# A four-layer transformer stack on one core: probabilities in four and eight slots, with a new order table

### Which function is being tuned?

```python
qkv = x @ W_qkv
q, k, v = jnp.split(qkv, 3, axis=-1)          # 16 heads of 64
attn = jnp.einsum('bhqd,bkhd->bhqk', q, k) * scale
attn = jax.nn.softmax(attn, axis=-1)
out = jnp.einsum('bhqk,bhkd->bhqd', attn, v).reshape(Bq, Tq, INNER)
return out @ W_out + b_out
```

### Which lines change?

The ring `pt` has four slots in layer 0 (three before) and eight in layers 2 and 3 (seven before). The tile grows by one slot; the query and key weights of layer 0, which lie in the late slots until the late layers begin, move up by one. The strings of `ORDER` are new for all four engines: the same number of steps of each stream, in another order. The start of each is shown.

```diff
-PT_RING = 3
+PT_RING = 4
 STACK_ROWS = 9 * DH
...
 ORDER = dict(
     PE=(
-        "8L S L 5S 2L 11S 6L 3S 2L T S T 2P S 6L 2P S T 2L S P T S P 6L S T 2P S 2L T 2P 3S T S 2P 4S T S 2P 2S 2P 2S L S "
-        "4L S T S 2L S T S 2P 6L S 2P T S 3L S T 3L S 2L 2P S K T S 2P 2K 3S 2L T S K 2P 2K 2S 3K 2S T S 2K 2P 2K 2S 2K S "
-        "2K S L S T S 2P S 3K S 2K T S 2P 2K S T S L 2K 2P 2L 2K T S 2P 2K 6L T 3L S 2P 5L S T 2P 3K S T 2P 2K 2L 3S 2P K "
...
+        "8L S L 5S 2L 11S 6L 3S 2L T S T 4P S 6L S T 2L S T 4P S 6L S T 3L S T 4P 3S 3L S T 4S T S 4P 4S L S T S 2L 2S T "
+        "S 4P 6L 2S T 3L S 5L S K T S 4P T S 2K 2L T K 2S 2K S T S 3K 4P T 2S 2K S 2K S 2K L 2K S 4P 2S L 3K 2S 2K 2L S T "
+        "S 2K 6L S 2K S 2K 2L T S 4P 2K S L T S 5L S 3K T 4P 2K S 2L K T S 2K 6L 2P T S 3K 2L 2P 2K 3L 3S 2L 2K L 2K T S "
...
     ),
     ACT=(
-        "9L 6G 3L G L 4G M 5L G 2E 4L 2E M 2R 5L 2R 2E 4L E M E 2R 5L 2E 2R 2E M 2R 2G 2E 2R 4G 2E 2R 2G 2R G M 2E G 4L "
...
+        "9L 6G 3L G L 4G M 5L G 2E 4L 2E 3R M 5L R 4E 3L R L 2R M 5L R 4E 3R M R 2G 2E 4G 2E 4R 3G M 2E G 4L 2E 3R M 5L R "
...
     ),
     DVE=(
-        "10L 4G 2L 2X 2G L 2G 2X G X G X 2L G 2X G 7L 3X 2L X 4K O K 2X O 6L 2X L X K X 2L 3K 2X O 5K 2X O X K X 2K 6L K "
...
+        "10L 4G 2L 2X 2G L 2G 2X G X G X 2L G 2X G 7L 3X 2L X 3K O 2K 2X 6L O 2X L X K X 3K 2L O 4K 2X O 2K 2X K X K X 6L "
...
     ),
     POOL=(
-        "28L 18A 8L 11A 13K A 9K 2A 5K 3A 8L 3A 8L 2Z 8A 17K A K A 14K 9L Z 2A 4L 2Z A 3Z 8L 4A Z A Z 2A 15K A 2K A 4K A "
...
+        "28L 16A 8L 16A 27K 8L 4A 8L 4A 2Z 4A 15K 9L 5K 2A 3K 2A 7K Z 2K Z 4L 4Z 2A 8L 6A 2Z 2A 15K 2A 3K 9L 5K 2A 4K 2A "
...
     ),
```

More of the change, by code:

```diff
@@ L283 @@
     PE=(
[12 rows of a table removed]
[12 rows of a table added]
     ),
     ACT=(
[8 rows of a table removed]
[8 rows of a table added]
     ),
     DVE=(
[9 rows of a table removed]
[10 rows of a table added]
     ),
     POOL=(
-        "28L 18A 8L 11A 13K A 9K 2A 5K 3A 8L 3A 8L 2Z 8A 17K A K A 14K 9L Z 2A 4L 2Z A 3Z 8L 4A Z A Z 2A 15K A 2K A 4K A "
-        "2K A 3K A K A 5K M 3Z 9L 2Z M Z 4L M 13L 4M 27K 8L 5K 2M 8L 2M 21L M 9L M 4L M 8L 2M 9L 2M 4L M 8L 2M 13L 3M 13L "
-        "4M 8L 4M 20L 5K "
+        "28L 16A 8L 16A 27K 8L 4A 8L 4A 2Z 4A 15K 9L 5K 2A 3K 2A 7K Z 2K Z 4L 4Z 2A 8L 6A 2Z 2A 15K 2A 3K 9L 5K 2A 4K 2A "
+        "5K 2Z M Z M 3Z M 17L 3M 8L 15K M 12K M 5K 2M 8L M 9L M 21L M 12L 3M 9L 2M 12L 3M 13L 2M 9L M 4L 3M 8L 5M 20L 5K "
     ),
```

### What did one profiled run look like?

One profiled execution on the slowest core, in us unless ns is written; L12 is line 12 of the kernel. 1 busy time (PEld: TensorE's weight loads), 2 busy tenths in 40 slices (PEclk: granted clock), 3 DMA queues, 4 the chain that ended last, 5 costly groups with the idle time before them and its releaser, 6 DMA issues. The chain is left out here.

```text
span 416.8 us, 9298 instructions
## 1 busy us (share of the span) xinstructions
PE 387.0 (93%) x3164; PEld 254.7 (61%) x3164; DVE 297.2 (71%) x815; ACT 267.3 (64%) x564; POOL 176.8 (42%) x228
## 2 busy tenths in 40 slices
PE   5989999999999999999998899898799998999966
PEld 4744666567656677665565466454356666777644
DVE  3789899555866359557877968986697887877430
ACT  3456563765566765666565795698357777779854
POOL 7914330421664424873687513824143332412200
PEclk9999999999999999999999999999689999999996
DMA  5882620000000000030000421003232313320000
GB/s 153 295 157 34 66 26 0 2 0 2 2 1 2 2 1 27 18 110 3 13 16 16 135 80 52 1 2 90 83 109 65 103 45 109 101 79 3 13 14 13
DMA packets 35071, 21.25 MB, mean 51 GB/s; under 512 B 22992, under 2 KB 31568, under 8 KB 34768
## 3 DMA queue, kind: packets, MB, share of 16 engines
q1 hardware_dynamic: 35024, 20.65, 18.9%
HBM read 16.97 MB, written 3.67 MB: 50 GB/s over the span
## 5 line engine op out<-in xcount | busy, mean ns | idle before, releaser
L1024 ACT ACTIVATE pt<-psum 128x512 f32<-128x512 f32 (+1 forms) x192 | 102.9, 560 | 72.9 <-PE psum L1749 23.3
L1250 DVE TENSOR_REDUCE negm<-psum 128x2 f32<-128x512 f32 x128 | 84.0, 683 | 16.6 <-PE psum L1619 11.0
L797 POOL TENSOR_TENSOR pairsum<-pt 128x256 f32<-128x256 f32 x64 | 47.0, 740 | 99.5 <-ACT pt L1024 96.4
L809 POOL COPY big<-mT 32x1024 bf16<-32x1024 bf16 x32 | 33.2, 1036 | 75.3 <-ACT mT L1011 74.1
L1667 PE MATMUL psum<-big 128*128 128x256 bf16 (+1 forms) x256 | 45.4, 260 | 3.8 <-ACT pt L1024 1.7
L1688 PE MATMUL psum<-big 64*128 64x256 f32 x256 | 39.5, 399 | 1.0 <-ACT pt L1024 0.9
L1247 DVE TENSOR_REDUCE negm<-psum 128x3 f32<-128x384 f32 x64 | 34.3, 554 | 7.9 <-PE psum L1604 7.4
L1736 PE MATMUL psum<-pt,room 128*64 128x256 f32 x256 | 34.7, 392 | 0.8 <-ACT pt L1024 0.7
L1667 PEld LDWEIGHTS psum<-big 128*128 128x128 bf16 x256 | 22.8, 97 | 16.8 <-ACT pt L1024 7.3
L1736 PE MATMUL psum<-pt,vpad 128*32 128x256 f32 (+1 forms) x512 | 30.9, 358 | 2.2 <-ACT pt L1024 1.9
L1570 PE MATMUL psum<-hT,pt 128*128 128x256 f32 x128 | 32.2, 395 | 0.0
(11 more groups left out here) (186 smaller groups left out, 835.9 us busy)
## 6 DMA issues: line engine op xcount, KB each, us to landing
big<-scratch SPq DMA_DIRECT2D x96, 96.0 KB
scratch<-room SPq DMA_DIRECT2D x48, 64.0 KB, 2.0
adj_s<-adj SPq DMA_DIRECT2D x16, 110.0 KB, 4.6
w0s<-w SPq DMA_DIRECT2D x1, 1536.0 KB, 7.0
w3s<-w SPq DMA_DIRECT2D x1, 1088.0 KB, 10.5
room<-wqk SPq DMA_DIRECT2D x8, 128.0 KB, 3.2
xT<-x_t SPq DMA_DIRECT2D x4, 128.0 KB, 2.1
w1s<-w SPq DMA_DIRECT2D x1, 512.0 KB, 8.5
```

Of the source, the lines that this page charges most:

```text
L797: nc.gpsimd.tensor_tensor(pairsum[:, u % SUM_RING, :], pt[:, pt_slot(u), 0:T], pt[:, pt_slot(u), T:2 * T], ALU.add).then_inc(pairsum_ready, 1)
L809: nc.gpsimd.tensor_copy(stacks[SHIFT_ROW:128, b % ROOMS, 0, GH * g:GH * (g + 1), :], mT[SHIFT_ROW:128, at % 2, :].unsqueeze(1).broadcast_t ...
L1024: nc.scalar.activation(pt[:, pt_slot(u), 0:width], psum[:, ST_BANK + u % 2, 0:width], ACT.Exp, scale=EXP_SCALE[layer]).then_inc(pt_ready, 1)
L1250: ins = nc.vector.tensor_reduce(negm[:, g, 0:NT, j], bk.rearrange("p (q k) -> p q k", q=NT), AX_X, ALU.max, negate=True)
```

### How fast was the old version?

| | before |
|---|---|
| median of 3 runs | 418.48 us (417.74 to 420.09) |
| the profiled execution | 418.54 us, span 416.8 us |
| TensorE busy | 387.0 us (93%) |
| its weight loads, which overlap | 254.7 us (61%) |
| VectorE busy | 297.2 us (71%) |
| ScalarE busy | 267.3 us (64%) |
| GpSimd busy | 176.8 us (42%) |
| probabilities (line 1024), 192 of them | 102.9 us, 560 ns each |
| values of layer 0 (line 1736), 256 matmuls | 34.7 us, 392 ns each |
| row sums of layer 0 (line 1749), 128 matmuls | 19.3 us, 380 ns each |

### Did it help?

The kernel now needs 0.88% more time.

The changed kernel took 421.49 us (median of six, 419.73 to 423.84) against 418.24 us before (median of six, 417.64 to 420.09). It is slower by 3.25 us. The ratio of the times, estimated from all executions and so not quite the quotient of the two medians, is 1.0088, with a 95% interval of 1.005 to 1.0127.

A forecast was written before the change was run, and what follows sets the result against it. TensorE was taken to bound the kernel wherever the change reaches it in the first layer. From 418.5 us, perhaps 2 us of waits for probabilities are recovered and the first layer gives 0: 416.5 us, between 411.5 and 421.5.

The forecast's parts named there:

- TensorE bounds layer 0: First layer, 140 to 180 us: TensorE busy 39.99 of 40 us, so a deeper ring gives it nothing less to do.
- ScalarE's waits for slots: ScalarE's exponentials idle 23.3 us in the first layer, 4.1 us in later ones; most of the first should go.
- About 2 of the 5.2 us: Whole run: of TensorE's 5.2 us idle time ended by probabilities, perhaps 2 us are recovered by the slots.
- The new order is worth nothing in layer 0: First layer: bursts of four heads with the same matmuls and weight loads, neutral if exponentials keep ahead; 0 us.
- The strongest way to the other side: First layer: each of sixteen bursts leaves a 0.4 us wait on full TensorE, ending at 423 us; chance of slower 0.24.
- its own terms: First layer: sixteen bursts with a wait of 0.4 us each add 6.4 us, less the 2 saved.
- The tail and the later layers: Later layers, dealt anew: 6.7 us idle (260 to 300 us) and 8.4 us in the tail can move either way.

The follow-up runs named there:

- the first three experiments: Four and eight slots against the kernel before: old order table 419.49 us, new order in layer 0 alone 422.7 us, behind layer 0 alone 419.8 us.

### Why was the prediction wrong?

It forecast 416.5 us and faster. The kernel took 421.49 us, 3.25 us more than before.

The main cause: the new order table makes TensorE wait in layer 0, the layer with 16 heads of 64, where it had hardly waited at all. With only the slots changed the kernel took 419.49 us (ratio 1.0016, no difference that can be told; a cost of up to 0.56% is not excluded); with the slots and the new order in layer 0 alone, and the old order behind it, 422.7 us (ratio 1.0125); with the new order behind layer 0 alone, 419.8 us (1.0057). In the profiled executions layer 0 takes 192.7 us where it took 189.4, and TensorE is idle for 5.6 us of it where it was for 2.3; its own work took 187.1 us both times.

Point by point:

- TensorE bounds layer 0 and a deeper ring gives it nothing to do less. Right: its work there, idle time left out, is 187.1 us before and after. It was read too one-sidedly. On an engine busy 39.99 of 40 us there is no idle time for an order to win, and an order that lets it wait loses at once.
- The slots remove most of ScalarE's waits for slots (23.3 and 4.1 us). Right: with the slots alone both vanished from its list. They were idle time of an engine that was not full, and no gain from their removal could be measured.
- About 2 of the 5.2 us that TensorE waited for probabilities come back. This is the first step that failed: with the slots alone these waits were 4.9 us, and with the whole change 4.1 us. Of the thirteen waits before the change, only two, 0.55 us in sum, were for an exponential that had itself waited for a slot. The others were for exponentials that had waited for their scores or for their turn on ScalarE, and no slot helps those.
- The new order is worth nothing in layer 0, neutral "as long as the exponentials keep ahead". This is the step that turned the sign. The exponentials did keep ahead: waits for them in that stretch are 1.6 us before and 1.6 us after. But TensorE waits for much else. That was 0.4 us before and is 3.6 us now. For products it reads: the updated x 0.8, maxima to be turned 0.5, pair sums 0.4 us. For PSUM banks that another engine had still to read: 1.0 us until ScalarE had copied the turned shifts, 0.4 + 0.3 us until VectorE had taken a maximum, 0.2 us until it had read a bank of the graph attention. The prediction looked at the one product that the change was about.
- The strongest way to the other side was a wait of 0.4 us behind each of sixteen bursts (the values and sums of four heads in a row), 423 us. The new table has fourteen such bursts in layer 0, so that its own terms give 5.6 us and not 6.4. It had the sort of loss right, small waits on a full TensorE, and its time was nearer than the forecast's: 3.3 us of idle time were added. Its cause is borne out in part at most: four waits, 1.4 us in sum, stand in or right behind a burst, and the other 2.2 us of waits do not. With seven of the fourteen bursts split by the step behind them the kernel took 425.39 us, more and not less. That run does not rule the bursts out: ScalarE's order was left as it was, and its copies of the turned shifts then came late at several places, 1.8 us at the one looked at closely, behind reciprocals for the bursts' second halves.
- The tail and the later layers can move either way. In the profiled executions the part behind layer 0 took 199.2 us before and 199.1 us with the new order in layer 0 alone, so a loss in layer 0 is not seen to be taken up by slack later. With the whole change it was 197.3 us in the one profiled execution, with less time at the lower clock (13.6 us against 17.0).

What stays open is which feature of layer 0's order costs, and in which engine's table. TensorE has thirteen waits there where it had five, none over 1.0 us. The new strings of one engine with the old strings of the others were not tried. Copying shift rows ahead of reciprocals and taking maxima ahead of outputs made it 433.46 us, since ScalarE then stood 17.9 us at the shift rows. The Trainium skill, in "PSUM — Partial Sum Buffer", section "Engine vs sequencer instructions", states that the queues of ScalarE, VectorE and GpSimd are strictly first in, first out. The trace agrees: with the swap, what stood behind the shift rows waited too, and VectorE's wait for reciprocals rose from 15.0 to 22.9 us. So both small steps away from the changed table that were tried lead up, and yet it is 3.2 us above the old one. The new table with three and seven slots was not tried, so that the order is shown to cost with the deeper rings only.

### What carries over to other kernels?

Where one engine is full, list all that it waits for in that stretch, the products it reads and the PSUM banks it writes into, not the one product that the change touches. A new order has to keep every one of them ahead, and here the others cost 3.2 us while the one in view cost nothing. Idle time on an engine that is not full is no sign of a gain: 27 us of waits for slots went away and the time did not fall. Where the full engine waits for such an engine, look one step further back: what had that one waited for? When a change couples a resource with a new order, run the resource with the old order first, and then cut the order in two at a point where both tables have dealt the same steps. Three kernels placed the loss in layer 0's order here, though the parts did not add up to better than a few tenths of a per cent.

### What did the runs show of the hardware?

The spread of one and the same kernel follows the clock that TensorE was granted. Of the kernel before, beside the first three experiments, executions at a mean granted clock of 0.988 to 0.992 took 415.4 to 415.9 us, those at 0.983 to 0.984 took 417.2 to 417.9 us, those at 0.967 to 0.971 took 420.1 to 420.9 us. In the profiled execution before, the clock was at the lower of its two levels, 1.2 of 2.4 GHz, for 10 us from 294 us on, and again in the tail. From 280 to 294 us TensorE had been busy 11.2 of 14.1 us. At a like clock the changed kernel is still slower: 419.7 and 420.0 us at 0.984, where the kernel before took 417.2 to 417.9 us. So about 2 us of the difference are there without the clock, in the two executions that had most of it. The times of the kernel before are in this comparison those taken beside the experiments.

A few steps moved by one to five places cost much when TensorE is full: sixteen swaps on two engines that are busy 64% and 71% of the time added 12 us. Layer 0 took 11.4 us of them: 8.6 us are idle time of TensorE, and in the other 2.8 us it counts as busy, with 3.4 us of the layer at the lower clock.

The same matmuls do not always take the same time. With the seven bursts split, the 1366 matmuls of the stretch of layer 0 kept TensorE busy for 189.4 us at a granted clock of 1.00, where they took 187.1 us in the changed kernel. So idle time alone does not tell the whole cost of an order.
